# A ten-layer graph network on one core: beta folded into the next layer's bias, one-operation scaling, and centering in halves chosen by the waiting work

### What does this kernel compute?

```python
def layer(x, params):                       # 10 times
    Wr, Wo, b, g, be = params
    h = jnp.einsum('nd,rdk->rnk', x, Wr)    # 5 relations
    agg = segment_sum(h[edge_type_5, src], dst)
    out = relu(agg + x @ Wo + b)
    y = out + x
    mu = mean(y); var = mean(square(y - mu))
    return (y - mu) * rsqrt(var + 1e-5) * g + be
...
x = layernorm(x + ten_layers(x))
x = layernorm(x + segment_sum(h16[edge_type_16, src], dst))
```

### What does the change do?

- The result of a layer of a node or target tile is kept without beta. The next layer's bias takes beta in (beta times the root weights, and beta itself in the relu's floor), worked out once at the start; the skip step adds the last beta.
- If the centering is in halves, the full shift is added when the halves are made, so that the scaling multiplies by gamma and by the inverse root in one operation. Such a tile then has no "norm" operation, unless it is a source tile, which has beta added. A whole centering keeps its "norm" operation, with gamma alone for node and target tiles.
- Whether a centering is in halves is no longer every second layer step: it is in halves if the work waiting for TensorE in the plan is more than that waiting for ScalarE. The last two layer norms may be in halves too.
- LATER goes from 0.3 to 0. The ring of gathered messages goes from 7 to 6 buffers, the picked tiles from 6 to 5, the squares from 2 to 3.

```diff
-RING = 7
-PICKS = 6
+RING = 6
+PICKS = 5
-HALVES = 0.5
-LATER = 0.3
+SQUARES, ROOTS, HALVED = 3, 2, 2
+MORE_ON_PE = 0.0
+LATER = 0.0
...
         elif kind == "z":
-            if st.kind == LAYER:
+            if st.kind == LAYER and (st.of("source") or st.h is None):
                 self.add("norm", st, done)
...
     def to_center(self, st, done):
-        if st.kind == LAYER and self.wants_halves(st):
+        if self.wants_halves(st):
...
     def wants_halves(self, st):
-        self.halves += 1
-        return self.halves * HALVES % 1.0 < HALVES
+        return self.waiting("PE") + MORE_ON_PE > self.waiting("ACT")
+
+    def waiting(self, engine):
+        return sum(COST.get(kind, 0.8) * len(q) for kind, q in self.queue.items() if ENGINE[kind] == engine)
...
                 def upper_half(st):
-                    act.activation(high[st.h % 2][:, :], st.x, ACT.Copy).then_inc(s["high"], 1)
+                    if st.kind == LAYER:
+                        done = act.activation(high[st.h % HALVED][:, :], st.x, ACT.Identity, bias=shift(st))
+                    else:
+                        done = act.activation(high[st.h % HALVED][:, :], st.x, ACT.Copy)
...
                 def norm(st):
-                    dve.tensor_scalar(st.x, st.x, vec[:, st.layer, 2:3], vec[:, st.layer, 3:4], ALU.mult,
-                                      ALU.add).then_inc(s["norm"], 1)
+                    if st.h is not None:
+                        done = dve.tensor_scalar(st.x, st.x, offset, None, ALU.add)
+                    elif st.of("source"):
+                        done = dve.tensor_scalar(st.x, st.x, scale, offset, ALU.mult, ALU.add)
+                    else:
+                        done = dve.tensor_scalar(st.x, st.x, scale, None, ALU.mult)
...
                 def lower_half(st):
+                    if st.kind == LAYER:
+                        done = dve.scalar_tensor_tensor(out=low[st.h % HALVED][:, :], in0=st.x, scalar=shift(st), in1=upper,
+                                                        op0=ALU.add, op1=ALU.subtract)
...
                 def scaled(st):
-                    if st.kind == LAYER:
+                    if st.kind == LAYER and st.h is None:
...
+                    elif st.kind == LAYER:
+                        done = dve.scalar_tensor_tensor(out=st.x, in0=centered, scalar=vec[:, st.layer, 2:3], in1=rstd,
+                                                        op0=ALU.mult, op1=ALU.mult)
```

More of the change, by code:

```diff
@@ L62 @@
           "fetch_relations": "SP", "save": "SP", "store_sums": "SP", "store_rows": "SP"}
-COST = {"mm": 0.84, "v": 0.84, "high": 0.58, "square": 0.62, "rstd": 1.34, "evac": 0.58, "first": 0.67, "low": 0.65,
-        "z": 0.67, "norm": 0.52, "pick": 0.64, "scan": 1.22, "add": 0.65, "unstage": 0.9, "join": 0.3, "put": 12.2,
+COST = {"mm": 0.84, "v": 0.84, "high": 0.58, "square": 0.57, "rstd": 1.34, "evac": 0.58, "first": 0.67, "low": 0.65,
+        "z": 0.67, "norm": 0.48, "pick": 0.64, "scan": 1.22, "add": 0.65, "unstage": 0.9, "join": 0.3, "put": 12.2,
         "get": 12.2, "gather": 12.2, "gather_target": 12.2, "scatter": 12.2}
@@ L80, in __init__ @@
         self.next_sum, self.nodes_stored, self.slot_free = 0, [], {}
-        self.halves, self.held = 0, []
+        self.held = []
         self.product_count, self.products_done = 0, {}
@@ L115, in ring @@
         if kind == "square":
-            return back("v", 2)
+            return back("v", SQUARES)
         if kind == "v":
@@ L119, in ring @@
         if kind == "rstd":
-            return back("z", 2)
+            return back("z", ROOTS)
         if kind in ("high", "low"):
-            return 0.0 if i < 2 else self.half_freed.get(i - 2)
+            return 0.0 if i < HALVED else self.half_freed.get(i - HALVED)
         if kind == "pick":
@@ L183, in place @@
         if kind == "q":
-            cost = 0.84 if st.h is None else 0.48
+            cost = 0.84 if st.h is None else 0.46
         self.free[engine] = start + cost
@@ L349, in finish @@
             if st.after.kind == LAST and st.of("node"):
-                self.add("q", st.after, done)
+                self.to_center(st.after, done)
             elif st.after.kind in (LAYER, LAST) and st.of("target"):
@@ L398, in build @@
         agg_rows = sb("agg_rows", [128, (AGGS - 1) * CH * D])
-        work = sb("work", [128, (LANES + 4) * COLS])
+        work = sb("work", [128, (LANES + SQUARES + ROOTS) * COLS])
         picked = [sb(f"picked{i}", [128, COLS]) for i in range(PICKS)]
@@ L403, in build @@
         stage = [sb(f"stage{i}", [128, COLS + 1], I32) for i in range(STAGES)]
-        high = [sb(f"high{i}", [128, COLS], F32R) for i in range(2)]
-        low = [sb(f"low{i}", [128, COLS], F32R) for i in range(2)]
+        high = [sb(f"high{i}", [128, COLS], F32R) for i in range(HALVED)]
+        low = [sb(f"low{i}", [128, COLS], F32R) for i in range(HALVED)]
         w_all = sb("w_all", [128, LAYERS, 128])
@@ L412, in build @@
         mean = sb("mean", [128, 128])
-        vec = sb("vec", [128, LAYERS, 4])
+        vec = sb("vec", [128, LAYERS, 8])
         eps = sb("eps", [128, 1])
@@ L422, in build @@
         x_buf = [work[:, i * COLS:(i + 1) * COLS] for i in range(LANES)]
-        sq_buf = [work[:, (LANES + i) * COLS:(LANES + 1 + i) * COLS] for i in range(2)]
-        rstd_buf = [work[:, (LANES + 2 + i) * COLS:(LANES + 3 + i) * COLS] for i in range(2)]
+        sq_buf = [work[:, (LANES + i) * COLS:(LANES + 1 + i) * COLS] for i in range(SQUARES)]
+        rstd_buf = [work[:, (LANES + SQUARES + i) * COLS:(LANES + SQUARES + 1 + i) * COLS] for i in range(ROOTS)]
         def slot(k):
@@ L484, in _ @@
                     sp.dma_start(w1_nat[part, :, part], w1.rearrange("r o f -> o r f")).then_inc(s["rel"], 16)
-                    for dest, a in ((bias_cols[part, :], bias), (vec[part, :, 2], gamma), (vec[part, :, 3], beta)):
+                    for dest, a in ((vec[part, :, 5], bias), (vec[part, :, 2], gamma), (vec[part, :, 3], beta)):
                         sp.dma_start(dest, a.rearrange("l d -> d l"), allow_slow_non_contiguous=True).then_inc(s["rel"], 16)
@@ L532, in _ @@
                 dve.wait_ge(s["same_f"], 2)
-                dve.wait_ge(s["p"], 1)
+                dve.wait_ge(s["turned"], 1)
                 for h in range(2):
@@ L542, in _ @@
                 dve.wait_ge(s["rel"], 16 * 10)
-                dve.tensor_scalar(vec[:, :, 0], bias_cols, -1.0, None, ALU.mult)
                 dve.tensor_copy(center_r[:, :], center[:, :])
-                then(dve.tensor_copy(vec[:, :, 1], bank[5][:, 0:LAYERS]))
+                dve.tensor_scalar(vec[:, :, 4], vec[:, :, 5], -1.0, None, ALU.mult)
+                dve.tensor_copy(vec[:, 0, 1:2], vec[:, 0, 5:6])
+                dve.tensor_scalar(vec[:, 0, 0:1], vec[:, 0, 5:6], -1.0, None, ALU.mult)
+                then(dve.tensor_tensor(vec[:, 1:LAYERS, 1], bank[5][:, 1:LAYERS], vec[:, 1:LAYERS, 5], ALU.add))
+                then(dve.tensor_scalar(vec[:, 1:LAYERS, 0], vec[:, 1:LAYERS, 1], -1.0, None, ALU.mult))
+                then(dve.tensor_tensor(vec[:, 1:LAYERS, 1], vec[:, 1:LAYERS, 1], vec[:, 0:LAYERS - 1, 3], ALU.add))
+                dve.wait_ge(s["p"], 1)
+                for i, b in ((6, 1), (7, 2)):
+                    then(dve.tensor_copy(vec[:, :, i], bank[b][:, 0:LAYERS]))
             @block.tensor
@@ L554, in _ @@
                 pe.wait_ge(s["rel"], 16 * 10)
-                pe.matmul(bank[5][:, 0:LAYERS], center[:, :], bias_cols, start=True, stop=True).then_inc(s["p"], 1)
+                for l in range(1, LAYERS):
+                    pe.matmul(bank[5][:, l:l + 1], w_all[:, l, :], vec[:, l - 1, 3:4], start=True, stop=True)
                 for r in range(RELS1):
@@ L559, in _ @@
                 last.then_inc(s["turned"], 1)
+                pe.wait_ge(s["z"], 9)
+                pe.matmul(bank[1][:, 0:LAYERS], center[:, :], vec[:, :, 1], start=True, stop=True)
+                pe.matmul(bank[2][:, 0:LAYERS], center[:, :], vec[:, :, 5], start=True, stop=True).then_inc(s["p"], 1)
             @block.scalar
@@ L614, in ready @@
         def ready(eng, st):
-            if st.kind == LAYER:
+            if st.l is not None:
                 eng.wait_ge(s["norm"], st.l + 1)
@@ L632, in half_used, with floor, shift, left_out @@
         def half_used(eng, st):
-            if st.h >= 2:
-                eng.wait_ge(s["q"], by_h[st.h - 2].n + 1)
+            if st.h >= HALVED:
+                eng.wait_ge(s["q"], by_h[st.h - HALVED].n + 1)
+        def floor(st):
+            return vec[:, st.layer, 4:5] if st.of("source") else vec[:, st.layer, 0:1]
+        def shift(st):
+            return vec[:, st.layer, 5:6] if st.of("source") else vec[:, st.layer, 1:2]
+        def left_out(st):
+            return vec[:, st.layer, 7:8] if st.of("source") else vec[:, st.layer, 6:7]
         def weight(st):
@@ L865, in centered @@
                         pe.wait_ge(s["low"], st.h + 1)
```

(52 more changed lines are left out.)

1 line of the change is left out of this document (removed).

### Where does the old version spend its time?

One profiled execution on the slowest core, in us unless ns is written; L12 is line 12 of the kernel. 1 busy time (PEld: TensorE's weight loads), 2 busy tenths in 40 slices (PEclk: granted clock), 3 DMA queues, 4 the chain that ended last, 5 costly groups with the idle time before them and its releaser, 6 DMA issues. The chain is left out here.

```text
span 6627.0 us, 68056 instructions
## 1 busy us (share of the span) xinstructions
PE 6147.7 (93%) x18224; PEld 3015.5 (46%) x18224; DVE 5181.3 (78%) x8083; ACT 3833.5 (58%) x6355; POOL 3867.6 (58%) x3021
## 2 busy tenths in 40 slices
PE   4889999999999999999999999999999999999997
PEld 2344444444444444444444444444444444455554
DVE  5879878877877788777877878877888788777775
ACT  2765676554555455454555545452338788777775
POOL 6778777858685867768585857768100000345473
PEclk7999999999999999999999999999999999999998
DMA  6223112333233332333233323433110000133332
GB/s 87 25 61 95 35 33 41 64 65 65 52 62 65 60 62 51 70 65 64 48 61 64 62 58 65 84 61 57 38 38 11 24 15 22 55 99 93 97 102 62
DMA packets 305367, 387.69 MB, mean 59 GB/s; under 512 B 134787, under 2 KB 151226, under 8 KB 305002
## 3 DMA queue, kind: packets, MB, share of 16 engines
q1 hardware_dynamic: 167402, 297.66, 15.1%
q0 software_dynamic: 137600, 85.68, 12.9%
HBM read 201.32 MB, written 179.70 MB: 57 GB/s over the span
## 5 line engine op out<-in xcount | busy, mean ns | idle before, releaser
L721 POOL DMA_INDIRECT ring<-message_sums,owner x2000 | 2602.1, 1301 | 1065.1 <-issue 596.7
L874 PE MATMUL bank<-work,mean 128*128 128x500 f32 x3550 | 1765.0, 593 | 34.2 <-ACT work L915 18.9
L915 ACT ACTIVATE work<-bank,eps 128x500 f32<-128x500 f32 x1775 | 1191.4, 671 | 705.3 <-PE bank L874 505.8
L895 ACT ACTIVATE work<-bank,vec 128x500 f32<-128x500 f32 x1500 | 993.7, 669 | 908.9 <-PE bank L874 469.2
L837 PE MATMUL bank<-work,w_all 128*128 128x500 f32 x2500 | 1268.5, 594 | 36.3 <-DVE work L974 14.5
L1003 DVE SCALAR_TENSOR_TENSOR work<-bank,vec,work 128x500 f32<-128x500 f32 x1250 | 912.1, 732 | 391.0 <-PE bank L837 264.6
L917 ACT ACTIVATE work<-work 128x500 f32<-128x500 f32 x1775 | 1100.7, 620 | 56.5
L854 PE MATMUL bank<-picked,rel 128*128 128x500 f32 x2500 | 1113.3, 588 | 19.5 <-DVE scanned L942 14.3
L931 DVE SCALAR_TENSOR_TENSOR picked<-kind,source 128x500 f32<-128x500 uint8 x1650 | 1028.8, 674 | 81.0 <-PE bank L854 69.8
L987 DVE SCALAR_TENSOR_TENSOR work<-bank,vec,work 128x500 f32<-128x500 f32 x1250 | 908.6, 731 | 196.6 <-ACT work L917 194.4
L863 PE MATMUL bank<-work,center 128*128 128x500 f32 x1762 | 911.8, 604 | 60.1 <-DVE work L987 47.9
(11 more groups left out here) (88 smaller groups left out, 5488.9 us busy)
## 6 DMA issues: line engine op xcount, KB each, us to landing
message_sums<-sums SPq DMA_DIRECT2D x275, 250.0 KB
message_sums_of_layers<-sums SPq DMA_DIRECT2D x275, 250.0 KB
agg_rows<-message_sums_of_layers SPq DMA_DIRECT2D x220, 250.0 KB
ring<-message_sums,owner POOLq DMA_INDIRECT x2000, 4.2
rows<-in_x SPq DMA_DIRECT2D x100, 250.0 KB
out<-rows SPq DMA_DIRECT2D x100, 250.0 KB
rows<-message_sums_of_layers SPq DMA_DIRECT2D x55, 250.0 KB
stage<-in_edge_type SPq DMA_DIRECT2D x100, 125.0 KB, 5.7
```

The source lines that it names most:

```text
L721: pool.indirect_dma_start(dest[:, c * D:(c + 1) * D], None, a, bass.IndirectOffsetOnAxis(ap=index[:, at:at + 1], axis=0)).then_inc(done, 16)
L874: pe.matmul(bank[5 + st.n % 2][:, 0:COLS], mean[:, :], sq_buf[st.n % 2], start=True, stop=True).then_inc(s["v"], 1)
L895: act.activation(sq_buf[st.n % 2], bank[2 + st.n % 3][:, 0:COLS], ACT.Square, bias=vec[:, st.layer, 1:2] if st.kind == LAYER else 0.0).the ...
L915: act.activation(rstd, bank[5 + n % 2][:, 0:COLS], ACT.Ln, bias=eps[:, 0:1]).then_inc(s["ln"], 1)
```

### How fast was the old version?

| | kernel before |
|---|---|
| median time | 6625.28 us |
| profiled execution | 6628.79 us, span 6627.0 us |
| granted TensorE clock, mean | 0.976 |
| TensorE (PE) busy | 6147.7 us |
| VectorE (DVE) busy | 5181.3 us |
| ScalarE (ACT) busy | 3833.5 us |
| GpSimd (POOL) busy | 3867.6 us |
| PE waits for the gathered messages | 126.8 us in 55 waits |
| PE busy from 5250 to 6400 us (target tiles, no source tiles left) | 1116.63 us of 1150 |

### What was expected?

The prediction took TensorE, busy 6147.7 us, to bound the kernel: 6625 - 260 (650 more halved centerings) + 25 (more waiting) = 6390 us, ratio 0.965, range 6270 to 6540.

### What happened to the run time?

Change in run time: -3.8%.

The kernel after takes 6378.33 us (median of 4 runs, 6367.52 to 6384.98) against 6627.41 us for the kernel before (now over four runs): a ratio of 0.9616, 95% interval 0.9599 to 0.9633, 249 us less.

A forecast was written before the change was run, and what follows sets the result against it.

The forecast's parts named there:

- The step that TensorE gains by the centering: Centering on TensorE: 1400 of 1775 in halves instead of 750, 650 more at 0.40 us each, 260 us less.
- The term of 25 us for what TensorE waits more: TensorE's waits: longer halved path, fuller engines and buffers held as before make it wait somewhat more, 25 us added.
- The smaller ring and LATER at 0 I take as nothing: Gather ring one buffer smaller and LATER put to 0 in the planned order: no effect on the time.
- the buffers that are held as before: Two buffers of halves, two of inverse roots, three of centered tiles: one reason for the 25 us of TensorE waits.
- The other two engines: ScalarE 397 us more, some 4230; VectorE 200 us less, about 4980; both stay under TensorE's 5890.
- The removed norm operations: VectorE loses some 1100 norms of 0.576 us in halved node or target layers, 634 us; each tile's chain shortens.
- The strongest rival: Source tiles fall behind, targets start late and starve TensorE at the end, halves queue: about 6700 us; slower given 0.10.

### Why was the prediction right in the time and wrong in the cause?

The forecast was 6390 us (6270 to 6540), faster; measured were 6378 us against 6627. The time is close, but the sum behind it does not hold, and its closeness is luck.

**Main cause.** The gain comes first from the order of work (node and target tiles no longer held back behind the source tiles, LATER from 0.3 to 0) together with the new buffer sizes (a third buffer for squares, rings of 6 and 5 instead of 7 and 6). Those two alone, put on the kernel before, give 6456 us against 6629, ratio 0.974, 2.6 of the 3.8 points. The buffers alone gave 6586 us (0.993), LATER alone nothing (1.0007). LATER at 0 takes about 100 us of waits, restarts and lower clock out of TensorE's first 4300 us either way (95 us with the old buffers, 123 with the new); with the old buffers 115 us come back after that, with the new ones none. On top of both come the results kept without beta, the scaling in one operation and small changes of the start and of the planner's costs: with these, and the old choice of halves, the kernel takes 6369 us (0.9618), 1.2 points more. The new choice of halves adds nothing: 0.9616 with it, 0.9618 without. The third buffer is not indispensable: the kernel after with two buffers of squares still takes 6451 us (0.973), so that other parts of the change can stand in for it.

**The step that TensorE gains by the centering (650 more in halves at 0.40 us each, 260 us) failed as the cause.** The unit price held, and there were 497 more halves instead of 650, about 190 us of TensorE's own work. But with the old choice of halves put back the kernel took 6369 us, no more than 6378. And the new choice put alone on the kernel before made it slower, 6715 us against 6623. The step took a share of 93% to mean that TensorE's work passes on to the end. But TensorE's own work, counted by the usual distances between starts of its instructions, was 5856 us of the 6627 before; some 770 us were waits, restarts and the lower clock, and that part is what moved: in the kernel after it is 712 us with the new choice and 506 us with the old one.

**The term of 25 us for what TensorE waits more failed.** In the kernel after, the new choice of halves lengthens waits, restarts and the lower clock by 206 us, the whole of its saving; 148 us of them are waits that the profile lists (450 instead of 302 us). Waits for gathered messages grew from 102 to 152 us, for rows of x from 47 to 78, for squares from 21 to 39; the other half is not laid to single waits. Why the halves make these arrive later was not isolated. They put one step more on ScalarE and one on VectorE into each tile's chain, 0.70 and 0.73 us, and make both engines fuller (ScalarE 4076 instead of 3866 us, VectorE 5009 instead of 4856); that either is the reason is an argument and not a measurement.

**"The smaller ring and LATER at 0 I take as nothing" failed most.** Alone, put on the kernel before, LATER at 0 was indeed nothing (6650 us against 6646); beside the other parts it is not. In the kernel after LATER at 0.3 costs 219 us (6597). With source tiles first but no idle time planned for them it still took 6565 us on a chip where the kernel before took 6646 (0.987), so most of the price is the precedence itself. With LATER at 0.3 the source tiles run ahead, and ScalarE is at 39% of one stage and 88% of the next. The Trainium skill (Perfetto Trace Analysis, Optimization Strategy) says that where the most-contended engine changes over time, interleaving the regimes may help. Here the more even mix is the faster one by 219 us, but TensorE stays the fullest engine in every stage, and most of the loss lies before these stages: 134 us until 4300 us, 101 us after, 72 of them between 5300 and 6300 us, where TensorE has 856 us of its own work instead of 928. That the swing of ScalarE is the reason is not shown.

**The squares' third buffer was not in the sum at all.** The prediction listed the buffers that are held as before and passed over the one that grew. Taken out of the kernel after, it costs 73 us (6451). The trace before showed the place: ScalarE's square stood for 597 us, 323 times, until the variance product had freed a buffer. This was idle time of an engine at 58%; in a fixed order it also delays what stands behind it. But the length of that wait is not its price: with the new buffer sizes alone it went, and the kernel before gained 43 us. The Trainium skill (Perfetto Trace Analysis, Optimization Strategy) reads the same gap repeating on the engine that should be full as a sign of too little buffer space; here the repeating wait stood on another engine, and it went with the third buffer.

**The other two engines** came near what was forecast, in part because errors cancel: VectorE 5009 us (forecast 4980) with 497 more lower halves instead of 650 and 914 norms gone instead of 1100, ScalarE 4076 (forecast 4230, with 150 halves too many; the upper half was dearer than forecast and the square of a halved tile cheaper). The removed norm operations are worth little by themselves: with a norm operation in every layer step again, VectorE had 337 us more and the kernel took 6410 us, 32 us more.

**The strongest rival** was that source tiles without their head start would fall behind and starve the end. They did end later: the last source-layer product starts at about 5140 us instead of 4680. But they starve the end by little: between 5300 and 6300 us TensorE has 928 us of its own work instead of 943. The rival was real where LATER alone went to 0 on the kernel before: there that product starts at 5250 us, the same window has 870 us of own work at a granted clock of 0.94, and all that the new order had gained earlier is lost.

What stays open: why the new buffer sizes keep the end full when LATER is 0; which other part does the same with two buffers of squares; which of the 1.2 points belong to the scaling, the costs or the start; and the share of the smaller rings, which were not run by themselves.

### What carries over to other kernels?

In a kernel whose engines follow a fixed planned order, a saving of work on the fullest engine is not a saving of time until its waits are counted: work out its own work from distances between starts, and ask of every change what it does to the rest. Look for repeated waits for a free buffer on less busy engines too, and measure what they are worth: 597 us of such a wait were worth 43 us alone. When a change has several parts, test them alone and in pairs: here two parts were worth 0 and 43 us alone and 173 us together.

### What did the hardware show that was not expected?

- A per-partition scalar costs time in ScalarE at the same shape: the upper half took 612 ns as a copy and 704 ns with a bias, the square 570 ns without and 670 ns with a bias. The Trainium skill (ScalarE: Activation LUTs, What ACT_TABLE_LOAD costs) states about 93 ns for such an operand; the 92 and 100 ns here agree. On VectorE the lower half took 670 ns without and 733 ns with the added shift, and a norm with one operation 525 ns, with two 576 ns; there the scalar and its operation came together, so that the price of either alone is not shown.
- TensorE's granted clock went roughly along with its waits, not with its work. The kernel with the least rest (506 us) had a mean of 0.982, the one with the most (1046 us) 0.970; the records show 226 us and 406 us at the lower of the two levels (1.2 instead of 2.4 GHz). Half of such a stretch is lost, so the 180 us of difference cost about 90 of the 540 us between the two. It is no strict order: the lowest mean, 0.968, belongs to the kernel with 914 us of rest.
